# Query and key rotation by an ACT copy and a POOL product, fp32 scores, and the second score block by pairs of banks

**Trace summary.** The page is one execution under the profiler, slowest core; times in us unless marked ns, Lnnn a source line. Parts: engine busy times, 40 slices in busy tenths (PEclk is TensorE's granted clock), DMA queues, the critical chain, the costliest instruction groups (busy, mean ns, idle before and its releaser), DMA issues.

```text
span 472.2 us, 8761 instructions; the slowest of 8 cores (463.2 to 472.2 us)
## 1 busy us (share of the span) xinstructions
PE 395.8 (84%) x3307; PEld 284.1 (60%) x3307; DVE 357.2 (76%) x905; ACT 244.8 (52%) x393; POOL 161.1 (34%) x171
## 2 busy tenths in 40 slices
PE   3869999866999957888888979889899777999994
PEld 1647777745887945566565657666676544544441
DVE  2498999888888747879789887959778784477783
ACT  3415445422343326757576776747667664344444
POOL 1122443214111433626256482744725430000003
PEclk9979999987999966989899998979989998999998
DMA  7960000000000000000000000000000000000000
GB/s 189 284 242 1 0 2 1 2 0 0 2 0 1 1 1 1 2 1 1 1 2 1 1 1 2 2 1 1 1 1 1 3 2 1 0 2 0 0 1 22
DMA packets 3321, 9.25 MB, mean 20 GB/s; under 512 B 304, under 2 KB 1840, under 8 KB 3024
## 3 DMA queue, kind: packets, MB, share of 16 engines
q1 hardware_dynamic: 3280, 8.70, 6.1%
HBM read 8.43 MB, written 0.26 MB: 18 GB/s over the span
## 4 chain that ended last, share of the span: by engine, by line
PE 49%; DVE 26%; issue 11%; ACT 6%; POOL 3%; DVEq 0%; POOLq 0%; ACTq 0%
PE ps L1308 7%; PE ps L1282 7%; PE ps L1260 5%; PE ps L1363 5%; PE ps L1373 4%; DVE probs_first L930 4%; DVE probs_second L937 3%; PE ps L1146 3%; PE ps L1147 3%; PE ps L1271 3%; ACT xn L363 2%; DVE xn L341 2%; DVE search_halves L1090 2%; PE ps L1185 2%; DVE fh L864 2%
## 5 line engine op out<-in xcount | busy, mean ns | idle before, releaser
L498 POOL TENSOR_TENSOR dense<-rot,dense 128x512 fp32r<-128x512 f32 x48 | 61.4, 1282 | 109.5 <-ACT dense L630 109.4
L616 ACT ACTIVATE probs_first<-probs_first 128x1024 f32<-128x1024 f32 x64 | 67.8, 1059 | 44.2 <-DVE probs_first L930 43.3
L930 DVE SCALAR_TENSOR_TENSOR probs_first<-ps,cst 128x1024 f32<-128x1024 f32 x64 | 76.3, 1216 | 10.4 <-PE ps L1282 10.0
L1282 PE MATMUL ps<-dense 32*128 32x512 f32 (+1 forms) x768 | 53.3, 379 | 17.9 <-DVE probs_first L930 9.9
L937 DVE SCALAR_TENSOR_TENSOR probs_second<-ps,cst 128x1024 f32<-128x1024 f32 x32 | 39.2, 1224 | 28.9 <-PE ps L1282 27.8
L1282 PEld LDWEIGHTS ps<-dense 32*128 32x128 f32 x768 | 32.2, 191 | 32.5 <-issue 16.5
L622 ACT ACTIVATE probs_second<-probs_second 128x1024 f32<-128x1024 f32 x32 | 33.9, 1060 | 30.7 <-DVE probs_second L937 30.7
L1308 PE MATMUL ps<-probs_first,vx 128*32 128x256 f32 x512 | 45.4, 430 | 0.8 <-ACT ot L708 0.8
L330 POOL TENSOR_TENSOR rstd<-vareps,minus_half 128x4 f32<-128x4 f32 x24 | 24.4, 1018 | 56.6 <-DVE vareps L318 56.5
L643 ACT ACTIVATE he<-ps,vec 128x512 f32<-128x512 f32 x32 | 22.0, 687 | 39.0 <-PE ps L1363 39.0
L630 ACT ACTIVATE dense<-rot 128x512 fp32r<-128x512 f32 x48 | 29.8, 622 | 10.3 <-DVE rot L902 9.9
(11 more groups left out here) (172 smaller groups left out, 898.7 us busy)
## 6 DMA issues: line engine op xcount, KB each, us to landing
w1s<-w_dram SPq DMA_DIRECT2D x1, 2048.0 KB, 11.7
w2s<-w_dram SPq DMA_DIRECT2D x1, 2048.0 KB, 16.7
cst<-consts_dram SPq DMA_DIRECT2D x1, 897.5 KB, 8.8
fh<-ints_dram SPq DMA_DIRECT2D x1, 576.0 KB, 16.6
x<-x_in SPq DMA_DIRECT2D x2, 256.0 KB, 6.9
wts<-weights_in_dram SPq DMA_DIRECT2D x1, 448.0 KB, 6.4
out_dram<-yout SPq DMA_DIRECT2D x1, 256.0 KB, 2.3
lat<-latent_dram SPq DMA_DIRECT2D x1, 144.0 KB, 3.2
```

The lines of the kernel that those rows point to most:

```text
L498: pool.tensor_tensor(slots(r, LO), rot[:, r % 2, :], slots(r, HI).bitcast(F32), ALU.subtract).then_inc(a_lo, 1)
L616: act.activation(p, p, ACT.Exp, scale=12.0 ** -0.5).then_inc(a_p, 1)
L930: dve.scalar_tensor_tensor(probs_first[:, k % 2, 2 * pair:2 * pair + 2, :, :].rearrange("p q i t -> p (q i) t"), ps[:, 2 + 2 * pair:4 + 2 ...
L1282: mm = pe.matmul(dst(q), dense[rows, ring, kp, KEY + j, keys], dense[rows, ring, qp, at:at + 2, queries], start=(i == 0), stop=(i == 2))
```

**Old kernel.**

| what | before |
|---|---|
| median of the timed runs | 474.17 us |
| the profiled execution | 474.01 us |
| its span on the slowest core (of 463.2 to 472.2 us) | 472.2 us |
| PE busy | 395.8 us (84%) |
| DVE busy | 357.2 us (76%) |
| ACT busy | 244.8 us (52%) |
| POOL busy | 161.1 us (34%) |
| mean granted TensorE clock, cores of the chip | 0.929 to 0.949 |

**Reference program.**

```python
Qr = rope((c_q @ W_QR).reshape(B, S, N_HEADS, D_HR).transpose(0, 2, 1, 3))
Kr = rope((x @ W_KR)[:, None, :, :])
...
Q = jnp.concatenate([Qc, Qr], axis=-1)
K = jnp.concatenate([Kc, Kr], axis=-1)
scores = jnp.einsum('bhqd,bhkd->bhqk', Q, K)
scores = jnp.clip(scores, -80.0, 80.0)
scores = jnp.where(causal, scores, -jnp.inf)
weights = jax.nn.softmax(scores / jnp.sqrt(jnp.float32(d_qk)), axis=-1)
attn = jnp.einsum('bhqk,bhkd->bhqd', weights, V)
```

**Modification.** Queries and keys are kept in fp32, in one copy, and a score is one fp32 matmul. ACT copies the projected bank out of PSUM, and POOL multiplies the copy by the rotation table; DVE no longer takes part. The second scores are written and clipped in two halves, each a pair of banks, and the first half is let go after the first clip of the macro. On PE the projections stand behind the weighing and around the two halves. On ACT the copy of the weighed values moves to the head of the macro, and the copies of the projections stand behind the exponential of the second scores. A projection waits for the ACT copy of the one before it, and no longer for the DVE rotation.

```diff
+            def rotate(r):                       # POOL; was on DVE
+                pool.wait_ge(a_qcopied, r + 1)
...
+                pool.tensor_tensor(slots(r), unturned[:, r % 2, :, :],
+                                   cst[:, at:at + T].unsqueeze(1).broadcast_to([P, HALVES, T]), ALU.mult).then_inc(a_qk, 1)
...
-            def high_half(r):                    # ACT
-                n = r // SIDES
-                act.wait_ge(a_qk, r + 1)
...
-                act.activation(slots(r, HI), rot[:, r % 2, :], ACT.Copy).then_inc(a_hi, 1)
+            def copy_projected(r):
+                act.wait_ge(a_proj, r + 1)
+                if r >= 2:
+                    act.wait_ge(a_qk, r - 1)
+                act.activation(unturned[:, r % 2, :, :].rearrange("p k t -> p (k t)"), ps[:, project_bank(r), :], ACT.Copy).then_inc(a_qcopied, 1)
...
+                    if m == 0 and live(s - 2):   # ACT, phase3
+                        copy_av(s - 2, par, 3)
+                    if m >= 1 and live(s - 1):
+                        copy_av(s - 1, 1 - par, m - 1)
                     if live(s - 1):
                         exp_first(k, 0)
...
+                    if live(s - 1):
+                        exp_second(k)
                     if m == (3 if s < NT else 1) and live(s - 4):
                         copy_logits(s - 4)
                     if live(s):
-                        high_half(s * STEPS + steps_at(m)[0])
-                    if live(s - 1):
-                        exp_second(k)
-                    if live(s) and m % 2 == 0:
-                        high_half(s * STEPS + steps_at(m)[1])
...
+                        for p in steps_at(m):
+                            copy_projected(s * STEPS + p)
...
-                    if live(s):                  # DVE, phase3
-                        rotate(s * STEPS + steps_at(m)[0])
                     if live(s - 1):
-                        clip_second(k)
-                    if live(s) and m % 2 == 0:
-                        rotate(s * STEPS + steps_at(m)[1])
+                        clip_second(k, 0)
+                        clip_second(k, 1)
...
-                    pe.wait_ge(a_qk, r)          # PE, project
+                    pe.wait_ge(a_qcopied, r)
...
-                for i, (kp, qp) in enumerate(((HI, HI), (HI, LO), (LO, HI))):   # PE, scores
-                    for q in range(4):
...
+                for q in members:
...
+                    mm = pe.matmul(dst(q), dense[rows, ring, KEY + j, keys], dense[rows, ring, at:at + 2, queries],
+                                   start=True, stop=True)
...
-                    if live(s) and (s, m) != (1, 0):        # PE, phase3
-                        project(s, par, steps_at(m)[0])
...
                         weigh(s - 1, 1 - par, m - 1)
                     if live(s - 1):
-                        second_scores(k)
+                        second_scores(k, 0)
+                    if live(s) and (s, m) != (1, 0):
+                        project(s, par, steps_at(m)[0])
...
+                    if live(s - 1):
+                        second_scores(k, 1)
                     if live(s) and m % 2 == 0:
                         project(s, par, steps_at(m)[1])
```

More of the change, by code:

```diff
@@ L78 @@
 C_LIM = C_TAB + 2 * T
-HI, LO = range(2)
 KEY, QUERY = 0, HALVES
@@ L180, in build @@
         gated = cut("gated", 2 * TILE, ("p (a t) -> p a t", dict(a=2)))
-        used[0] = max(used[0], 2 * 2 * TILE + RING * 2 * SIDES * HALVES * T + 2 * 2 * T)
+        used[0] = max(used[0], 2 * 2 * TILE + RING * SIDES * HALVES * T + 2 * HALVES * T)
         wgu = cut("wgu", 2 * HIDDEN, None, R32)
@@ L202, in build @@
         axl = cut("axl", 2 * TILE, ("p (a t) -> p a t", dict(a=2)), R32)
-        dense = cut("dense", RING * 2 * SIDES * HALVES * T, ("p (n a k t) -> p n a k t", dict(n=RING, a=2, k=SIDES * HALVES)), R32)
-        rot = cut("rot", 2 * 2 * T, ("p (a t) -> p a t", dict(a=2)))
+        dense = cut("dense", RING * SIDES * HALVES * T, ("p (n k t) -> p n k t", dict(n=RING, k=SIDES * HALVES)))
+        unturned = cut("unturned", 2 * HALVES * T, ("p (a k t) -> p a k t", dict(a=2, k=HALVES)))
         xn4 = cut("xn4", TILE, ("p (j c) -> p j c", dict(j=TB)))
@@ L276, in steps_at, with slots @@
             return ((0, 1), (2,), (3, 4), (5,))[m]
-        def slots(r, part):
+        def slots(r):
             n, side = r // SIDES, r % SIDES
-            return dense[:, n % RING, part, HALVES * side:HALVES * side + HALVES, :].rearrange("p k t -> p (k t)")
+            return dense[:, n % RING, HALVES * side:HALVES * side + HALVES, :]
         def out_bank(n):
@@ L386, in build @@
         a_s, a_cl, a_p, a_av, a_ot = sem("p3_scores_done"), sem("p3_clipped"), sem("p3_probs_ready"), sem("p3_av_done"), sem("p3_av_copied")
-        a_hi, a_lo = sem("p3_qk_hi_ready"), sem("p3_qk_lo_ready")
+        a_qcopied = sem("p3_qk_copied")
         a_f1, a_fd, a_ftok, a_f2, a_oT, a_wo, resid3 = (sem("p3_out_turned"), sem("p3_denominators"), sem("p3_out_normalised"),
@@ L493, in last_norm @@
                                        ALU.subtract, ALU.mult).then_inc(x4_ready, 1)
-            def low_half(r):
-                pool.wait_ge(a_hi, r + 1)
-                pool.tensor_tensor(slots(r, LO), rot[:, r % 2, :], slots(r, HI).bitcast(F32), ALU.subtract).then_inc(a_lo, 1)
+            def rotate(r):
+                pool.wait_ge(a_qcopied, r + 1)
+                if r // SIDES >= RING:
+                    pool.wait_ge(a_s, 4 * HALVES * (r // SIDES - RING + 1))
+                at = C_TABQ if r % SIDES else C_TABK
+                pool.tensor_tensor(slots(r), unturned[:, r % 2, :, :],
+                                   cst[:, at:at + T].unsqueeze(1).broadcast_to([P, HALVES, T]), ALU.mult).then_inc(a_qk, 1)
             def phase3(s, par):
@@ L504, in phase3 @@
                         for p in steps_at(m):
-                            low_half(s * STEPS + p)
+                            rotate(s * STEPS + p)
                     if m == 1 and live(s + 1):
@@ L613, in exp_first @@
             def exp_first(k, pair):
-                act.wait_ge(a_cl, 3 * k + pair + 1)
+                act.wait_ge(a_cl, 4 * k + pair + 1)
                 p = probs_first[:, k % 2, 2 * pair:2 * pair + 2, :, :].rearrange("p q i t -> p (q i t)")
@@ L619, in exp_second @@
             def exp_second(k):
-                act.wait_ge(a_cl, 3 * k + 3)
+                act.wait_ge(a_cl, 4 * k + 4)
                 p = probs_second[:, k % 2, :, :, :].rearrange("p q i t -> p (q i t)")
                 act.activation(p, p, ACT.Exp, scale=12.0 ** -0.5).then_inc(a_p, 1)
-            def high_half(r):
-                n = r // SIDES
-                act.wait_ge(a_qk, r + 1)
-                if n >= RING:
-                    act.wait_ge(a_s, 3 * HALVES * (n - RING + 1))
-                act.activation(slots(r, HI), rot[:, r % 2, :], ACT.Copy).then_inc(a_hi, 1)
+            def copy_projected(r):
[3 more added lines that the diff above has]
+                act.activation(unturned[:, r % 2, :, :].rearrange("p k t -> p (k t)"), ps[:, project_bank(r), :], ACT.Copy).then_inc(a_qcopied, 1)
             def copy_logits(t):
@@ L894, in _ @@
             tile_steps(dve, phase2, 1)
[L897 to L904, removed]
             def normalise(n):
@@ L922, in _ @@
             first_limits = cst[:, C_LIM:C_LIM + T].unsqueeze(1).broadcast_to([P, 4, T])
-            second_limits = cst[:, C_LIM + T:C_LIM + 2 * T].unsqueeze(1).broadcast_to([P, 4, T])
+            second_limits = cst[:, C_LIM + T:C_LIM + 2 * T].unsqueeze(1).broadcast_to([P, 2, T])
             def clip_first(k, pair):
@@ L928, in clip_first @@
                     dve.wait_ge(a_av, k - 1)
-                dve.wait_ge(a_s, 3 * k + pair + 1)
+                dve.wait_ge(a_s, 4 * k + pair + 1)
                 dve.scalar_tensor_tensor(probs_first[:, k % 2, 2 * pair:2 * pair + 2, :, :].rearrange("p q i t -> p (q i) t"),
@@ L932, in clip_first, with clip_second @@
                                          ALU.max, ALU.min).then_inc(a_cl, 1)
[L935 to L938, removed]
+            def clip_second(k, pair):
+                dve.wait_ge(a_s, 4 * k + pair + 3)
+                dve.scalar_tensor_tensor(probs_second[:, k % 2, 2 * pair:2 * pair + 2, :, :].rearrange("p q i t -> p q (i t)"),
+                                         ps[:, 2 + 2 * pair:4 + 2 * pair, 0:T], -CLIP, second_limits, ALU.max, ALU.min).then_inc(a_cl, 1)
             def block_stats(n):
@@ L1273, in values, with scores, second_scores @@
                     mm.then_inc(a_vdone, 1)
-            def scores(k, dst, keys, queries, signals):
+            def scores(k, dst, keys, queries, members, signals):
                 ring, j = k // HALVES % RING, k % HALVES
-                for i, (kp, qp) in enumerate(((HI, HI), (HI, LO), (LO, HI))):
-                    for q in range(4):
[L1280 to L1285, removed]
+                for q in members:
```

(28 more changed lines are left out.)

**Forecast.** The prediction took attention to be bound by a loop between PE and DVE through score banks 2 to 5. Plus 29, minus 4 and plus 2 us made plus 27 us: 501 us, range 483 to 519.

**Outcome.** New time over old: 1.1445, so slower.

The changed kernel takes 542.88 us, the median of 4 runs (541.6 to 544.1), against 474.36 us of the kernel before beside it. The ratio is 1.1445 [1.1414, 1.1477]: 68.5 us slower. Ratios here leave out executions in which the cores of one die were held at a lower clock than the other's, so a ratio can differ from a quotient of medians.

What follows compares the result with a forecast made beforehand.

Steps and rivals of the forecast that it cites:

- The link through ACT: Macros 0 and 2: exponential, copy, projection and turn follow the last clip, 2.82 us where 0.14 stood; plus 29 us.
- the clock: PE's longer pauses may cost clock as well; no size given.
- The other macros: The 18 macros outside the 14 even ones gain 0.2 us on average, at most 0.6 us: minus 4 us.
- the turn of a tile: There the copy comes ahead of rounding the next tile's input, about 0.3 us each time: plus 2 us.
- DVE's relief: DVE loses 681 ns of rotation per projection, 48 projections; last clip about 0.6 us sooner. Counted in full: 446 us.

**Why the prediction had the direction and missed the size.**

The forecast was 501 us, 483 to 519; the kernel took 542.88 us.

**The link through ACT: right, and the main cause.** Each tile's attention runs in four parts, the macros 0 to 3. The forecast said that in macros 0 and 2 the second projection waits for ACT's copy of the first, that ACT makes that copy only after the exponential of the second scores, and that PE's next first scores stand behind it. The changed kernel's PE waited 34.4 us in 14 places for this copy. With only the copies put ahead of the exponential again the kernel took 489.26 us, 53.6 of the 68.5 us less. The Trainium skill, "PSUM — Partial Sum Buffer", section "Engine vs sequencer instructions", says that the queues of ScalarE, VectorE and GpSimd are strictly first in, first out; the trace agrees, since the copy starts at 345.93, behind the exponential of 344.97, though its bank had been projected by 343.56 and ACT stood idle for 0.52 us just before that exponential.

**Its size: the step that failed is the price of the work behind the pause.** The forecast put exponential, copy, projection and turn at the durations of an undisturbed stretch, 2.82 us, and named the clock without giving it a price. In macro 2 of the fifth tile they took 4.06 us. Exponential and copy came as priced: 1.72 us from the end of the last clip to the second projection, 1.68 forecast. Projection and turn took 2.34 us where 1.14 was forecast: PE had stood without any instruction for 2.43 us, and the work behind that, projection, turn and the next first scores, took 4.02 us at a mean granted clock of 0.58. With 16 unused matmuls in the pause and ACT as late as before, the same work took 2.39 us at 1.00 (projection and turn 1.32 of it), and the kernel 520.55 us: 22 us less, 27 us by the ratios. That is more than half of the 42 us by which the forecast was too low. The forecast had 2.1 us for each macro 0 and 2, 29 us for 14 of them. In the fifth tile they grew by 3.3 and 4.2 us; over the seven tiles, on the slowest core of each trace, the 14 went from 94.8 to 151.5 us.

**The other macros: wrong.** The forecast let macros 1 and 3 and the last tile gain 0.2 us a macro, 4 us in all. Macros 1 and 3 grew by 1.0 and 0.7 us in the fifth tile, and from 96.5 to 113.1 us over the seven tiles, and the last tile's last three macros from 18.0 to 18.4. The forecast did not follow the second move on ACT, the copy of the weighed values at the head of the macro: it waits for PE's weighing, and the exponentials of the first scores, ready to run since the clip, wait behind it, as does the copy that the output projection needs. In macro 1 of the change the first clip starts at 333.13 and the copy at 335.63, and the exponential only after that. These are the rows, DVE's, ACT's and PE's, in the timeline of the changed kernel:

```profile
333.13 2.36 DVE L921 SCALAR_TENSOR_TENSOR probs_first<-ps,cst 128x1024 f32<-128x1024 f32 x2 [1.27 <-PE ps L1269]
...
335.63 0.38 ACT L709 ACTIVATE ot<-ps 128x256 f32<-128x256 f32 x1 [4.85 <-PE ps L1296]
335.91 1.05 ACT L619 ACTIVATE probs_first<-probs_first 128x1024 f32<-128x1024 f32 x1
...
338.78 0.71 PE L1322 MATMUL ps<-wts,oT 128*128 128x128 f32 x4 [0.45 <-ACT oT L716]
```

With this move alone undone the kernel stayed at 545.02 us; undone together with the other it gave 7.6 us, 489.26 to 481.63. It is a loss that the first link hides: the seven macros 1 took 45.2 us before, 53.5 with the change, 52.7 and 53.8 with the one or the other move undone, and 46.5 with both. Macro 3 goes with the projections' copies alone: its seven took 51.3 us before, 59.6 with the change, 60.2 with the weighed values' copy moved back and 51.5 with the projections' copies ahead of the exponential. Which wait makes macro 3 longer was not followed.

These parts add up to more than 68.5 us because the first clip of the stage starts 8.5 us sooner on the core of the changed kernel (168.1 against 176.6 us), for a reason that was not looked for. The 2 us that the forecast set down for the turn of a tile were not measured by themselves.

**DVE's relief: as forecast in macro 2, and not in 1 and 3.** The forecast expected the last clip to end 0.6 us sooner after the start of the first scores. In macro 2 of the fifth tile it ended 5.51 us after it where 6.12 stood; in macros 1 and 3 it ended later, 7.55 and 7.19 us where 5.99 and 6.54 stood. The fp32 scores were counted as even. In the timelines at full clock a half of the second scores takes PE 0.70 us where the whole took 0.62, and the first scores 1.14 where they took 0.97. With ACT's order and the first projection's place put back, and fp32 scores, split block and POOL product kept, the ratio was 1.0009 [0.9968, 1.005], over five of ten executions: by that, gain and cost balance. Which of the three gives and which takes was not tried singly.

**The place of the first projection.** It was not priced. With ACT's order back and the projection left behind the weighing the kernel took 481.63 us, 1.0149 [1.0091, 1.0207]; with the projection ahead of the weighing again 475.20 us, 1.0009, over the same five executions; the median of all ten is 480.92.

**What to carry to other kernels.**

When a step moves to another engine, look for what frees its source: here one PSUM bank served all projections, so the engine that empties it sets when PE goes on, and an instruction placed ahead of that copy, even one whose own result is needed only later, becomes part of PE's loop. Where a trace shows the clock low behind pauses of such a length, a pause on PE is priced with the work behind it at that clock, and not with its own length alone. Two faults in one order can hide each other: the smaller shows only once the larger is undone.

**What the runs showed of the hardware that was not expected.**

A pause of 2.43 us on TensorE was followed by 4.02 us of work at a mean granted clock of 0.58, and behind all 14 such pauses of that core the clock was 0.50 to 0.59. With the copies ahead of the exponential the pauses were 0.80 to 0.96 us, and the work behind them ran at 1.00 in 12 of 14 places and at 0.50 in two, so the length of the pause alone does not settle it. With 2.16 us of unused matmuls in the long wait and 0.37 us left idle it ran at 1.00. Work that nobody needs made the kernel 22 us faster than the change without it, 27 us by the ratios.
